# Start of a transformer block and the slots of its round: weights prepared inside the first round, q and k projected before v

**Profiler page.** How to read it: one execution, slowest core, us unless ns; L and a number is a source line. 1 busy time by engine, 2 the same in 40 slices (tenths; PEclk the granted TensorE clock), 3 DMA queues, 4 the chain that set the end, 5 groups by cost and what they waited for, 6 DMA issues and landing times.

```text
span 2260.4 us, 60487 instructions
## 1 busy us (share of the span) xinstructions
PE 2031.3 (90%) x16562; PEld 1439.2 (64%) x16562; DVE 1679.5 (74%) x5864; ACT 1359.5 (60%) x2625; POOL 1326.8 (59%) x2187
## 2 busy tenths in 40 slices
PE   2789998999989999999989999999999999999986
PEld 2446666666666666666667666666666666666655
DVE  5578787877777787777777778777777778777751
ACT  0356665666666566666656666565666656666663
POOL 2246665556666565665656666565566655566553
PEclk6799999999999999999999999999999999999998
DMA  3233333223333223333322333332233332233310
GB/s 94 71 92 93 93 106 95 82 72 99 84 104 102 79 79 89 92 95 104 97 73 77 91 93 106 100 90 74 83 93 94 106 93 83 68 92 94 94 40 27
DMA packets 196073, 197.22 MB, mean 87 GB/s; under 512 B 49818, under 2 KB 170778, under 8 KB 195610
## 3 DMA queue, kind: packets, MB, share of 16 engines
q1 hardware_dynamic: 177236, 174.24, 26.9%
q0 software_dynamic: 6144, 16.79, 2.8%
q10 hardware_dynamic: 12288, 1.60, 0.4%
HBM read 37.85 MB, written 17.83 MB: 25 GB/s over the span
## 4 chain that ended last, share of the span: by engine, by line
PE 73%; DVE 6%; issue 6%; DMA 5%; SPq 3%; ACT 3%; ACTq 3%; POOL 1%; DVEq 0%; POOLq 0%
PE pv_bank L867 12%; PE st_bank L826 11%; PE ffn_bank L935 11%; PE acc_bank L955 10%; PE s_bank L849 10%; PE front_bank L884 6%; PE front_bank L894 4%; PE acc_bank L908 3%; ACTq L493 2%; DMA q_aug<-parts 2%; SPq L312 2%; PE ffn_bank L908 2%; PE front_bank L875 2%; DMA q_aug<-m_parts 2%; DVE s_bank L583 1%
## 5 line engine op out<-in xcount | busy, mean ns | idle before, releaser
L583 DVE CUSTOM_DVE_ANT_0 s_bank<-s_bank,mask 128x512 f32<-128x512 f32 (+3 forms) x2048 | 964.2, 510 | 240.3 <-PE s_bank L849 237.0
L505 ACT ACTIVATE prob<-st_bank 128x512 f32<-128x512 f32 x1280 | 737.0, 598 | 478.5 <-PE st_bank L826 323.6
L415 POOL TENSOR_SCALAR_AFFINE_SELECT prob<-prob 128x256 f32<-128x256 f32 (+1 forms) x1280 | 463.4, 371 | 637.1 <-ACT prob L505 629.6
L849 PE MATMUL s_bank<-k_aug,q_aug 102*128 102x512 bf16 (+3 forms) x2048 | 498.2, 305 | 69.9 <-DVE row_max L583 67.3
L826 PE MATMUL st_bank<-q_aug,k_aug 112*128 112x128 bf16 (+3 forms) x3584 | 512.1, 248 | 52.2 <-issue 22.0
L826 PEld LDWEIGHTS st_bank<-q_aug,k_aug 112*128 112x128 bf16 (+1 forms) x3584 | 243.2, 99 | 257.9 <-ACT prob L505 109.7
L428 POOL TENSOR_TENSOR h_lo<-h_full,h_hi 128x512 fp32r<-128x512 f32 x256 | 328.2, 1282 | 124.6 <-ACT h_hi L561 121.7
L867 PE MATMUL pv_bank<-prob,v_aug 128*32 128x512 f32 (+3 forms) x4096 | 358.4, 445 | 0.2 <-POOL prob L415 0.2
L935 PE MATMUL ffn_bank<-x2T_hi,w1T 128*128 128x256 f32 x1024 | 286.4, 312 | 37.8 <-ACT h_full L557 18.9
L583 DVE DVE_READ_ACCUMULATOR2_ANT row_max<- 128x1 f32 x2048 | 283.4, 138 | 0.7
L849 PEld LDWEIGHTS s_bank<-k_aug,q_aug 102*128 102x128 bf16 x2048 | 184.0, 99 | 130.4 <-DVE row_max L583 94.5
(11 more groups left out here) (111 smaller groups left out, 2928.9 us busy)
## 6 DMA issues: line engine op xcount, KB each, us to landing
q_aug<-parts SPq DMA_DIRECT2D x384, 128.0 KB, 2.4
k_aug<-parts SPq DMA_DIRECT2D x384, 128.0 KB, 2.5
res<-emb SPq DMA_DIRECT2D x32, 512.0 KB, 4.7
yT<-y_raw SPq DMA_DIRECT2D x128, 128.0 KB
inv_denom<-inv_scratch SPq DMA_DIRECT2D x64, 256.0 KB
out<-res SPq DMA_DIRECT2D x32, 512.0 KB, 3.0
q_aug<-m_parts ACTq DMA_DIRECT2D x384, 4.0 KB, 1.8
emb<-table,ids POOLq DMA_INDIRECT x128
```

What stands on the lines that cost most here:

```text
L415: pool.affine_select(out=v, in_=v, compare_op=ALU.is_ge, fill=0.0, base=0, pattern=pat, channel_multiplier=-1).then_inc(zero_done, 1)
L505: act.activation(prob[:, m, :], st_bank[n % 2][:], ACT.Exp).then_inc(exp_done, 1)
L583: ins = dve.tensor_tensor_reduce(bank_cols, bank_cols, mask[:, T - w:T], 1.0, MASKED, ALU.add, ALU.max, row_max[:, g % 2, GH * h + qb:GH * ...
L849: ins = pe.matmul(s_bank[n % 2][:, col:col + w], q_aug[0:K_SCORES, bp, GH * g + h, qb * P:qb * P + P], k_aug[0:K_SCORES, bp, GH * g + h, 0 ...
```

**Timings so far.**

- median of three runs: 2251.43 us (2250.68 to 2258.94)
- the profiled execution's own time: 2262.15 us
- its span in the profile: 2260.4 us
- mean granted TensorE clock: 0.962
- busy TensorE matmul / weight load: 2031.3 us (90%) / 1439.2 us (64%)
- busy VectorE / ScalarE / GpSimd: 1679.5 us (74%) / 1359.5 us (60%) / 1326.8 us (59%)
- busy TensorE, first 20 us, next 20 us, next 20 us: 3.31 us, 4.23 us, 11.78 us

**Task.**

```python
h = jnp.take(weight, idx, axis=0)                       # 32 x 512 x 256
h = h + attn(layernorm(h), W_attn, W_proj)
h = h + ffn(layernorm(h), W1, b1, W2, b2)

# attn: q, k, v = split(x @ W_attn.T); scores = q.k / sqrt(16) + slope_h * (j - i), causal; softmax; @ v; @ W_proj.T
# ffn:
def _quantize(W):
    gamma = jnp.mean(jnp.abs(W))
    return jnp.clip(jnp.round(W / (gamma + 1e-5)), -1.0, 1.0)
h = relu(x @ _quantize(W1).T + b1)
out = h @ _quantize(W2).T + b2
```

**Change tried.** The gather of the first batch is waited for before the feed-forward's weights, the projection's weights and the score constants are loaded. The feed-forward's weights are summed, made ternary (W1 on VectorE, W2 on GpSimd), transposed and evacuated (by ScalarE) in the slots of the round t = -1; the last four pieces of the attention weights are merged into fewer VectorE instructions. In every round the q and k groups 0 and 1 (eight heads) are projected in slots 4 and 7, v in slots 10 and 13; the spreads of those groups are issued in slots 6 and 9, and that of group 2 in slot 20.

```diff
+W_QKV, W_PROJ, W_SUMMED, W_LEVELS, W_TERNARY = 14, 15, 17, 20, 24
+W_PROJ_SLOT, W_SUM_SLOT, W_LEVELS_SLOT = 8, 8, 9
+W_CHUNK_SLOT = {24 + 2 * n: n for n in range(FFN_CHUNKS)}
...
-V_SLOT = {4: 0, 6: 1}
-QK_SLOT = {9: 0, 13: 1, 18: 2, 21: 3}
+QK_SLOT = {4: 0, 7: 1, 18: 2, 21: 3}
+V_SLOT = {10: 0, 13: 1}
...
-SPREAD_SLOT = {13: 0, 15: 1, 22: 2, 23: 3}
+SPREAD_SLOT = {6: 0, 9: 1, 20: 2, 23: 3}
...
@@ SyncE
             load_ids(0)
                 sp.dma_start(raw_attn, w_attn.rearrange("(j p) c -> p j c", p=P)).then_inc(attn_in, 16)
-                sp.dma_start(raw_proj, w_proj.rearrange("(j p) c -> p j c", p=P)).then_inc(attn_in, 16)
+                sp.wait_ge(emb_in, 64)
                 sp.dma_start(raw_w1.rearrange("p (j c) -> p j c", c=C),
                              w1.rearrange("(j p) c -> p j c", p=P)).then_inc(ffn_w_in, 16)
                 sp.dma_start(raw_w2.rearrange("p (j c) -> p j c", c=FF),
                              w2.rearrange("(j p) c -> p j c", p=P)).then_inc(ffn_w_in, 16)
+                sp.dma_start(raw_proj, w_proj.rearrange("(j p) c -> p j c", p=P)).then_inc(proj_in, 16)
+                score_constants(0)
+                score_constants(1)
...
@@ GpSimd
+            def second_ternary():
+                pool.wait_ge(w_step, W_LEVELS)
+                for half in range(2):
+                    w = raw_w2[:, FC * P * half:FC * P * half + FC * P]
...
+                    pool.tensor_scalar(below2, w, w_thr[:, 3:4], None, ALU.is_lt).then_inc(w2_step, 1)
...
+                    pool.tensor_scalar(w, w, w_thr[:, 1:2], None, ALU.is_gt).then_inc(w2_step, 1)
...
+                    pool.tensor_tensor(w, w, below2, ALU.subtract).then_inc(w2_step, 1)
...
@@ ScalarE
+            def ffn_weights(n):
+                act.wait_ge(w_mm, n + 6)
+                dst = w1T[:, :, 256 * n:256 * n + 256] if n < 4 else w2T[:, 2 * n - 8:2 * n - 6, :]
+                act.copy(dst, ffn_w_bank[n % 2][:].rearrange("p (c f) -> p c f", c=2)).then_inc(w_ev, 1)
...
-            act.wait_ge(w_ready, 1)
             schedule(act, iteration)
...
@@ VectorE
-            for k in range(FC // 2):
-                link(dve.tensor_copy(w1T[:, :, 256 * k:256 * k + 256], chunk(4 + k)))
-                evacuated(4 + k)
-            for k in range(FC // 2):
-                link(dve.tensor_copy(w2T[:, 2 * k:2 * k + 2, :], chunk(8 + k)))
-                evacuated(8 + k)
-            dve.drain().then_inc(w_ready, 1)
+            attention_weights(0)
+            attention_weights(1)
+            dve.wait_ge(emb_in, 64)
+            for n in range(2):
+                statistics(emb[:, 0], 0, (2 * n, 2 * n + 1), 0, 4 * n)
+            value_weights()
+            normalise(emb[:, 0], 0, range(NT), 0, ln1_done)
             schedule(dve, iteration)
...
@@ TensorE
-            pe.wait_ge(w_ready, 1)
...
             def iteration(t, par):
+                if isinstance(t, int) and t == 0:
+                    pe.wait_ge(w_ev, FFN_CHUNKS)
                 for slot in range(SLOTS):
+                    if isinstance(t, int) and t == -1:
+                        ffn_weights(slot)
```

More of the change, by code:

```diff
@@ L45 @@
 TERMS = 6
[L50 to L54, removed]
+W_QKV, W_PROJ, W_SUMMED, W_LEVELS, W_TERNARY = 14, 15, 17, 20, 24
+FFN_CHUNKS = FC
+W_PROJ_SLOT, W_SUM_SLOT, W_LEVELS_SLOT = 8, 8, 9
+W_CHUNK_SLOT = {24 + 2 * n: n for n in range(FFN_CHUNKS)}
 class Batch:
@@ L210, in block_program @@
         w_thr = sb("w_thr", [P, 4], F32)
-        ones = qk_rest[:, 0:P]
+        ones = y_raw[:, 0:P]
         raw_attn = prob[:, 0:3, :].rearrange("p a b -> p (a b)").rearrange("p (j c) -> p j c", c=C)
@@ L217, in block_program @@
         below = h_full[:].rearrange("p a b c -> p (a b c)")
+        below2 = yT[:].rearrange("p c t -> p (c t)")
         s_bank = [bank("s_bank0"), bank("s_bank1")]
@@ L230, in max_bank @@
             return acc_bank if g in OUT_BANK_GROUPS else front_bank
-        w_bank = [front_bank, ffn_bank, acc_bank, pv_bank]
+        attn_w_bank = [front_bank, ffn_bank, acc_bank, pv_bank]
+        ffn_w_bank = [ffn_bank, pv_bank]
         inv_scratch = nc.dram_tensor("inv_scratch", [CC, 8, 1, T], F32, kind="Internal").ap()
@@ L240, in block_program @@
         aug_const_in = sem("aug_const_in")
-        w_step = sem("w_step")
-        w_mm = sem("w_mm")
-        w_ready = sem("w_ready")
+        proj_in = sem("proj_in")
+        w_step, w2_step = sem("w_step"), sem("w2_step")
+        w_mm, w_ev = sem("w_mm"), sem("w_ev")
         ids_in = sem("ids_in")
@@ L323, in iteration @@
                         if not isinstance(t, Batch) and t < 2:
-                            sp.wait_ge(w_ready, 1)
+                            sp.wait_ge(w_ev, FFN_CHUNKS)
                         sp.dma_start(res[:, par], emb[:, par]).then_inc(res_in, 16)
@@ L355, in iteration, with score_constants @@
                             sp.dma_start(inv_denom[:], inv_scratch[c].to_broadcast([8, D, T])).then_inc(inv_in[c], 16)
-            load_ids(0)
-            with nc.allow_non_contiguous_dma(reason="small columns"):
-                sp.dma_start(raw_attn, w_attn.rearrange("(j p) c -> p j c", p=P)).then_inc(attn_in, 16)
-                sp.dma_start(raw_proj, w_proj.rearrange("(j p) c -> p j c", p=P)).then_inc(attn_in, 16)
[L361 to L367, removed]
+            def score_constants(par):
                 sp.dma_start(q_aug[0:ALIBI_ROWS, par, :, :].rearrange("p h t -> p (h t)"),
@@ L375, in _ @@
                              k_const[ALIBI_ROWS:, :]).then_inc(aug_const_in, 16)
+            load_ids(0)
+            with nc.allow_non_contiguous_dma(reason="small columns"):
+                sp.dma_start(raw_attn, w_attn.rearrange("(j p) c -> p j c", p=P)).then_inc(attn_in, 16)
+                sp.wait_ge(emb_in, 64)
+                sp.dma_start(raw_w1.rearrange("p (j c) -> p j c", c=C),
+                             w1.rearrange("(j p) c -> p j c", p=P)).then_inc(ffn_w_in, 16)
+                sp.dma_start(raw_w2.rearrange("p (j c) -> p j c", c=FF),
+                             w2.rearrange("(j p) c -> p j c", p=P)).then_inc(ffn_w_in, 16)
+                sp.dma_start(raw_proj, w_proj.rearrange("(j p) c -> p j c", p=P)).then_inc(proj_in, 16)
+                score_constants(0)
+                score_constants(1)
+                sp.dma_start(b1_col[:], b1.rearrange("(j p) -> p j", p=P)).then_inc(bias_in, 16)
+                sp.dma_start(b2_row[:], b2.rearrange("(a c) -> a c", a=1).to_broadcast([P, C])).then_inc(bias_in, 16)
             load_ids(1)
@@ L451, in reciprocal_root @@
                                    ALU.pow).then_inc(rstd_step[which], 1)
+            def second_ternary():
+                pool.wait_ge(w_step, W_LEVELS)
+                for half in range(2):
+                    w = raw_w2[:, FC * P * half:FC * P * half + FC * P]
+                    if half:
+                        pool.wait_ge(w2_step, 3)
+                    pool.tensor_scalar(below2, w, w_thr[:, 3:4], None, ALU.is_lt).then_inc(w2_step, 1)
+                    pool.wait_ge(w2_step, 3 * half + 1)
+                    pool.tensor_scalar(w, w, w_thr[:, 1:2], None, ALU.is_gt).then_inc(w2_step, 1)
+                    pool.wait_ge(w2_step, 3 * half + 2)
+                    pool.tensor_tensor(w, w, below2, ALU.subtract).then_inc(w2_step, 1)
             def iteration(t, par):
+                if isinstance(t, int) and t == 0:
+                    pool.wait_ge(bias_in, 32)
                 for slot in range(SLOTS):
+                    if isinstance(t, int) and t == -1 and slot == W_LEVELS_SLOT:
+                        second_ternary()
                     if slot in NORM_SLOT:
@@ L476, in _ @@
             gather(1, 1, range(NT))
-            pool.wait_ge(bias_in, 32)
             schedule(pool, iteration)
@@ L505, in exp_unit @@
                 act.activation(prob[:, m, :], st_bank[n % 2][:], ACT.Exp).then_inc(exp_done, 1)
+            def ffn_weights(n):
+                act.wait_ge(w_mm, n + 6)
+                dst = w1T[:, :, 256 * n:256 * n + 256] if n < 4 else w2T[:, 2 * n - 8:2 * n - 6, :]
+                act.copy(dst, ffn_w_bank[n % 2][:].rearrange("p (c f) -> p c f", c=2)).then_inc(w_ev, 1)
             def iteration(t, par):
+                if isinstance(t, int) and t == 0:
+                    act.wait_ge(bias_in, 32)
                 for slot in range(SLOTS):
+                    if isinstance(t, int) and t == -1 and slot in W_CHUNK_SLOT:
+                        ffn_weights(W_CHUNK_SLOT[slot])
                     if present(t):
@@ L561, in iteration @@
                         act.copy(h_hi[:, 2 * u:2 * u + 2, :], h_full[:, n % 2]).then_inc(f1_hi, 1)
-            act.wait_ge(bias_in, 32)
-            act.wait_ge(w_ready, 1)
             schedule(act, iteration)
@@ L628, in y_reciprocal, with link, chunk, attention_weights @@
                 dve.reciprocal(v, v).then_inc(y_rec, 1)
+            steps = [0]
+            def link(ins):
+                steps[0] += 1
```

(75 more changed lines are left out.)

**After the run.** The kernel now needs 9.9% more time.

The changed kernel takes 2477.01 us (median of 4 runs, 2470.85 to 2481.75) against 2251.18 us before (4 runs): ratio 1.0993, 95% interval 1.0959 to 1.1027. It is slower by about 10%.

The account below looks back on a forecast made before the run. TensorE was taken as busy nearly all the time in the middle, stalled by the late inv_denom: net 3 us in some 31 rounds, 93 us, less 20 us at the start, 2251 + 73, about 2325 us (2215 to 2385, 8 in 10).

Parts of the forecast that it names:

- The delay was put at 5.5 us: SyncE queue, every round: both early spreads come ahead of inv_denom, so its load leaves some 5.5 us later.
- net 3 us in each of some 31 rounds: Every round: TensorE's stall of about 5 us less ScalarE's saved 2.14 us wait, taken as net 3 us, 93 us in all.
- What comes back is ScalarE's 2.14 us wait for the late spread.: Every round: ScalarE's 2.14 us wait for the late spread, which holds VectorE and then TensorE, is saved.
- TensorE stalls about 5 us.: Output projection, every round: no slack behind GpSimd's multiply by inv_denom, so its late load stalls TensorE about 5 us.
- The start: 20 us expected: Kernel start: first transpose near 18 us instead of 46.10 us; part of those 28 us is lost in the first round, 20 kept.
- The way to the other side: Delay hidden by later projection or earlier free queue; gains of 20 us and up to 2 us a round: about 2175 us; faster 0.22.

**Why the prediction was right in direction and wrong in size.**

The prediction gave 2325 us, 2215 to 2385 us, slower with a chance of 0.72. It came to 2477 us. Below, a mean round is the mean over the whole rounds up to 2100 us, from the store of one output to the next, and "ahead of the projection" is from that store to the first matmul of the output projection.

**What held.** The cause was named: the queue of SyncE issues in order, the two early spreads (of q and k of the first eight heads) come ahead of the load of inv_denom, the inverse softmax denominators that GpSimd multiplies in just ahead of the output projection, and the projection has no slack for it. This is the main cause: with the two spreads moved behind that load, and nothing else, the ratio to the kernel before fell from 1.0993 to 1.0219, and the mean round from 74.08 to 68.96 us. The delay was put at 5.5 us and is 6.8 us (load 13.56 us after the store of the round, 6.74 us before). The Trainium skill, in "DMA: Bandwidth & Descriptors", section "Issuing engines are not separate DMA queues", says that the time to initiate a DMA is usually small relative to the DMA itself. In this trace it is not small: one DMA of a spread, 128 KB, takes some 0.64 us to issue (3.85 us for six) and 2.4 us to land, and the twelve of both spreads keep the queue from an urgent load for 7.61 us.

**The step that failed: "net 3 us in each of some 31 rounds"**, about 5 us of stall for the late load less 2 us that come back. The mean round grew by 7.18 us (66.90 to 74.08 us); from the first store to the last this is 203.3 of the 207.8 us between the two profiled executions. With the changes taken back one after the other, the 7.18 us are 5.12 us for the late load, 3.19 us that the step had put at nothing, less 1.13 us that come back:

- Put at nothing: what the new slots of q, k and v cost TensorE even with the load on time, that is, with both early spreads moved behind it. TensorE's wait for GpSimd at the projection no longer appears, and still the mean round is 3.19 us longer ahead of the projection than before the change (16.12 against 12.94 us), 1.79 us of it idle time and 1.40 us longer busy time. 1.46 us of it go with the slot of k, as the next paragraph shows.
- "What comes back is ScalarE's 2.14 us wait for the late spread." With both spreads behind the load, the part from the projection on is 1.13 us shorter in the mean round than before the change (52.83 against 53.96 us), 0.58 us of it idle time. In the changed kernel 0.75 us of idle time are saved there (4.02 to 3.27 us), but the matmuls take 1.16 us longer, and nothing is left.
- "TensorE stalls about 5 us." Moving the spreads behind the load takes 5.12 us off the mean round, so the size came out near; but it was meant as waiting alone, and only some 3.5 us are waiting (87.8 us in 25 rounds). Some 1.7 us are slower matmuls from the projection on (51.11 us of busy time against 49.40 us with the load on time). That the two add up to the forecast is luck. In one round in mid-kernel, the first eight matmuls of the projection took 3.60 us behind a wait of 3.14 us, and the stretch of 3.70 us from their start was granted a clock of 0.55, near the lower level of 1.2 GHz; before the change they took 1.99 us at 1.00. The Trainium skill, in "TensorE: Matmul & The Clock Gate", section "What's actually happening", has two clock levels, 1.2 and 2.4 GHz, with the lower one for an idle engine. The trace agrees in this stretch.

**What was not seen.** k of the first eight heads was put into slot 7, where ScalarE waits for the row maxima and issues three DMAs ahead of the evacuation (2.81 to 2.99 us without work, some 1.8 us of them issuing). With the spreads already out of the way, moving k alone to slot 8 brought the ratio from 1.0219 to 1.0018, and the mean round from 68.96 to 67.40 us. The slower matmuls ahead of the projection go for the most part with this slot and not with the late load: TensorE's busy time there is 13.83 us in the changed kernel, 13.74 us with the load on time, 12.79 us with k in slot 8 as well, and 12.34 us before the change. In the changed kernel the second spread, too, waits for this k: the low one of its three bf16 parts, made by GpSimd, ends 0.13 us before that spread's first issue. How much of the delay of 6.8 us comes from there is open, since k was not moved with the spreads left ahead. So the new slots had two faults, and without both the kernel, with the small gain of the new start in it, runs within 0.33% of the kernel before. Even so its mean round is 1.73 us longer ahead of the projection than before the change (14.66 against 12.94 us) and 1.22 us shorter from it on; whether the 1.73 us come from v, which now stands beside the projection, is open.

**The start: 20 us expected, about 6 us measured.** The first transpose came where it was expected (18.40 us, forecast 18 us; 46.10 us before). Of these 28 us the forecast let 8 us be lost again in the first round, and some 22 us were. With the new start alone, all slots as before, the kernel took 2261.26 us, ratio 0.9973 (0.9946 to 0.9999). GpSimd waited some 22 us for the second batch's ids, which had been left behind more than 3 MB of weights and constants, with the first q's low part behind it; with those ids loaded first, the kernel with both spreads behind the load gained 14.1 us (2317.93 to 2303.79 us).

**The way to the other side**, a delay hidden because TensorE reaches the projection later, was real in part: with the load on time the mean round's projection started 16.12 us after the store, 12.94 us before the change. With only one spread ahead of the load, which then left 3.0 us later than with none (medians), the ratio rose by 1.58 points; with two, 5.9 us later, by 7.74 points. From one spread to two the load left another 3.0 us later and a round took 3.79 us more, 2.40 us of it idle TensorE and 1.39 us longer busy time.

**What to carry to other kernels.**

Treat an issuing queue as an engine: before work is moved earlier in it, list what stands behind it there, with issue times, and look for the load whose consumer already waits. Price a stall of TensorE with the matmuls behind it: here 4.52 us more idle time in the mean round came with 2.67 us more busy time for the same work (62.28 to 64.95 us, granted clock 0.980 to 0.946). A saved wait counts only if the stretch that held it is shorter in the trace after, in the mean of many rounds, since one round can mislead: single rounds gave back nothing in the changed kernel and 2 us with the load on time, where the mean of the latter was 1.13 us. A moved piece of work also meets what its new slot holds already. When a start is reordered, the small loads (ids, indices) go with the work that needs them, not with the large ones behind which they happened to stand.

**What the runs showed that was not expected.**

- None of the 25 rounds of the changed kernel showed a granted clock of 1.00 over its whole length, against 9 of 28 before; the longest of them, 78.1 us, was granted 0.91. The same instructions took 75.5 us more TensorE time.
- Delay and cost were far from proportional: inv_denom 3.0 us later (medians of the rounds) cost 1.33 us a round (70.29 against 68.96 us), 5.9 us later cost 5.12 us (74.08 us).
- On GpSimd a comparison of 128x1024 float32 values with a per-partition threshold took 2.85 to 3.41 us, and the same comparison on VectorE 0.75 and 1.19 us.
